# Order of the second-layer bias load, and pacing of the last batch's sends, in a routed expert kernel

**Profile.** The page is one execution under the profiler, slowest core; times in us unless marked ns, Lnnn a source line. Parts: engine busy times, 40 slices in busy tenths (PEclk is TensorE's granted clock), DMA queues, the critical chain, the costliest instruction groups (busy, mean ns, idle before and its releaser), DMA issues.

```text
span 362.2 us, 8730 instructions
## 1 busy us (share of the span) xinstructions
PE 334.4 (92%) x2648; PEld 272.5 (75%) x2648; DVE 258.6 (71%) x720; ACT 189.2 (52%) x333; POOL 119.5 (33%) x124
## 2 busy tenths in 40 slices
PE   7999999999998693976999999999999999999980
PEld 4556777677677492864888888989898998989870
DVE  5167999899898597287897666757677676757670
ACT  2589979979979351431444333345454343535220
POOL 5025211741735601174233333232313132242322
PEclk9999999999999877896999999999999999999996
DMA  7998954956882218333234432333333243433312
GB/s 228 371 323 265 304 161 157 275 195 216 271 253 60 91 51 184 32 104 66 38 61 60 60 54 37 47 51 54 49 58 45 47 54 53 60 45 51 40 20 29
DMA packets 51113, 41.82 MB, mean 115 GB/s; under 512 B 28542, under 2 KB 46527, under 8 KB 50943
## 3 DMA queue, kind: packets, MB, share of 16 engines
q1 hardware_dynamic: 40798, 27.36, 27.9%
q0 software_dynamic: 7872, 11.77, 17.6%
q10 hardware_dynamic: 2400, 2.13, 1.8%
HBM read 22.28 MB, written 13.86 MB: 100 GB/s over the span
## 4 chain that ended last, share of the span: by engine, by line
PE 84%; issue 5%; ACT 5%; DMA 1%; SPq 1%; POOLq 1%; POOL 0%; DVE 0%; ACTq 0%; DVEq 0%
PE o_ps L796 29%; PE s_ps L778 16%; PE t_ps L778 15%; PE s_ps L643 7%; PE o_ps L665 5%; PE proj L605 4%; PE proj L630 3%; PE proj L680 2%; PE proj L613 2%; PE t_ps L653 1%; DMA w1l<-WvB 1%; ACT w1h L937 1%; ACT w1l L930 1%; ACT w2h L937 1%; ACT probsT L918 1%
## 5 line engine op out<-in xcount | busy, mean ns | idle before, releaser
L547 POOL DMA_INDIRECT out<-y,xm x39 | 60.9, 1563 | 135.3 <-DVE y L1710 128.9
L1052 ACT ACTIVATE g<-s_ps,b_sb,down 128x256 f32<-128x256 f32 (+1 forms) x100 | 45.6, 519 | 91.0 <-PE s_ps L778 76.9
L796 PE MATMUL o_ps<-w2h,gl 128*128 x312 | 85.9, 275 | 2.0 <-issue 2.0
L796 PE MATMUL o_ps<-w2h,gh 128*128 x312 | 86.0, 276 | 1.5 <-issue 1.5
L796 PE MATMUL o_ps<-w2l,gh 128*128 x312 | 86.0, 276 | 1.5 <-issue 1.5
L1674 DVE TENSOR_SCALAR gh<-g,up 128x512 f16<-128x512 f32 x78 | 38.0, 488 | 43.0 <-ACT g L1052 35.8
L1052 ACT ACTIVATE g<-t_ps,b_sb,down 128x256 f32<-128x256 f32 (+1 forms) x92 | 42.7, 525 | 43.4 <-PE t_ps L778 36.7
L1676 DVE SCALAR_TENSOR_TENSOR gl<-g,up,gh 128x512 f16<-128x512 f32 x78 | 58.6, 752 | 2.8
L778 PE MATMUL s_ps<-xT,w1h 128*128 128x256 f16 (+1 forms) x400 | 53.2, 260 | 5.6 <-issue 5.6
L778 PE MATMUL t_ps<-xT,w1h 128*128 128x256 f16 (+1 forms) x368 | 50.4, 261 | 2.7 <-issue 2.6
L515 POOL DMA_INDIRECT rows<-send,place x32 | 33.8, 1056 | 33.7 <-DVE place L1376 25.4
(11 more groups left out here) (226 smaller groups left out, 494.1 us busy)
## 6 DMA issues: line engine op xcount, KB each, us to landing
staged<-W2T SPq DMA_DIRECT2D x8, 1024.0 KB, 7.7
staged<-W1T SPq DMA_DIRECT2D x7, 1024.0 KB, 4.9
rows<-send POOLq DMA_DIRECT2D x8, 260.0 KB, 4.2
x_own<-x SPq DMA_DIRECT2D x2, 512.0 KB, 4.7
w2l<-W1T SPq DMA_DIRECT2D x1, 1024.0 KB, 10.3
out<-x_own ACTq DMA_DIRECT2D x2, 512.0 KB, 6.9
b_sb<-b SPq DMA_DIRECT2D x1, 1024.0 KB, 6.3
out<-y,xm POOLq DMA_INDIRECT x39
```

What stands on the lines that cost most here:

```text
L547: pool.indirect_dma_start(out=out, out_offset=bass.IndirectOffsetOnAxis(ap=xm[:, t % MB, r, META - 1:META].bitcast(I32), axis=0), in_=y2[: ...
L796: i = nc.tensor.matmul(y_ps[n % 2][:, 0:D], l[:, t % 2, m, r * P:(r + 1) * P], w[:, bass.ds(e, 1), m * D:(m + 1) * D].rearrange("p a n -> ...
L1052: i = nc.scalar.activation(g[:, m, 0:width(t)], h_ps[group % 4][:, at:at + width(t)], ACT.Gelu, bias=b1_sb[:, bass.ds(e, 1), m:m + 1].rear ...
```

**Old kernel.**

- time, median of 3 runs: 363.58 us (362.84 to 365.61)
- profiled execution, its own time: 363.97 us
- its span: 362.2 us
- TensorE busy: 334.4 us, 92%
- VectorE busy: 258.6 us, 71%
- ScalarE busy: 189.2 us, 52%
- GpSimd busy: 119.5 us, 33%
- chain that ended last: PE 84%, issue 5%, ACT 5%

**Reference program.**

```python
def _L0_ffn_ref(x, Wr, W1, b1, W2, b2):
    B, S, H, M, E, K = (4, 512, 256, 1024, 8, 2)
    logits = jnp.einsum('bsh,eh->bse', x, Wr)
    probs = jax.nn.softmax(logits, axis=-1)
    top_v, top_i = jax.lax.top_k(probs, K)
    top_v = top_v / jnp.sum(top_v, axis=-1, keepdims=True)
    out = jnp.zeros_like(x)
    for e in range(E):
        w_e = jnp.sum(jnp.where(top_i == e, top_v, 0.0), axis=-1)
        h = jnp.einsum('bsh,mh->bsm', x, W1[e]) + b1[e]
        h = jax.nn.gelu(h, approximate=False)
        y = jnp.einsum('bsm,hm->bsh', h, W2[e]) + b2[e]
        out = out + y * w_e[..., None]
    return out
x = x + _L0_xattn_ref(_layernorm(x, axis=-1), ctx_768, Wq, bq, Wk, bk, Wv, bv)
x = x + _L0_ffn_ref(_layernorm(x, axis=-1), Wr, W1, b1, W2, b2)
```

**Modification.** SyncE loads the rows of tile 2 (`load_rows(MINI)`) before it waits for the staging memory and loads the second-layer biases, instead of after. GpSimd sends the last batch's rows in four groups of two; ahead of each group but the first it waits until all sends before it have landed. The scatter of tile 1 moves from behind all eight sends to behind the first four.

```diff
@@ SyncE @@
             load_rows(0)
             load_rows(1)
 
+            sp.wait_ge(tables_ready, 2)
+            sp.wait_ge(sent[0], 16 * QT * 4)
+            load_rows(MINI)
             sp.wait_ge(low_ready, UNITS - 1)
             sp.dma_start(b2_sb[:], b2.partition_broadcast(P)).then_inc(b2_in, 16)
-            sp.wait_ge(tables_ready, 2)
-            sp.wait_ge(sent[0], 16 * QT * 4)
-            for t in range(MINI, FIRST_LATE):
+            for t in range(MINI + 1, FIRST_LATE):
                 load_rows(t)
@@ GpSimd @@
             scatter(0)
-            send_rows(B - 1, 0)
-            send_rows(B - 1, 1)
-            for t in range(1, FIRST_LATE):
+            for k in range(2):
+                for q in range(0, QT, 2):
+                    if k or q:
+                        landed = 2 * QT * ((B - 1) // 2) + QT * k + q
+                        pool.wait_ge(sent[(B - 1) % 2], 16 * landed)
+                    send_rows(B - 1, k, range(q, q + 2))
+                if k == 0:
+                    scatter(1)
+            for t in range(2, FIRST_LATE):
                 scatter(t)
```

**After the run.** The kernel now needs 3.6% less time.

| | before | after |
|---|---|---|
| time, median of 10 runs each | 364.40 us (362.84 to 366.48) | 351.26 us (350.83 to 354.34) |
| ratio, 95% interval | | 0.9643 (0.9612 to 0.9675) |
| profiled execution, its own time | 363.97 us | 352.75 us |
| its span | 362.2 us | 351.0 us |
| TensorE busy | 334.4 us, 92% | 331.2 us, 94% |

The kernel is 13.1 us faster; the kernel before was timed again beside it, which is why its median differs a little from the 363.58 us of three runs. In the profiled executions all that precedes the change runs 1.56 us later after than before (TensorE transposes the last batch's rows at 133.31 instead of 131.75 us in the chain of waits), so 1.56 us has to be added to a gain that is read as the difference of two start times.

A forecast was written before the change was run, and what follows sets the result against it. The prediction took TensorE to bound the kernel around the change. Its terms, 5.6 + 2.2 + 4 - 2 = 9.8 us saved, gave about 353.5 us, range 348 to 360.

The forecast's parts named there:

- The gap ahead of tile 2: Before tile 2's first matmul on TensorE: 5.57 us wait for late rows; loading them first removes 5.6 us plus 2.2 slow clock.
- finds quieter queues: SyncE's load of tile 2's rows: issued near 130.5 instead of 133.82, ahead of the biases, it should land before 137.
- Pauses between the sends: TensorE in tile 2's second layer, during the last batch's eight sends: sending in twos saves 4 of 7.5 us.
- Tile 4's rows: Load waits for tile 0's scatter, issued at 146 and unmoved; TensorE, now early, may wait 2 us there.
- The way to a slower kernel: Pauses fail, send train stretches from 10 to 17 us, delaying scatters and loads: 366 us; chance 0.04 of over 1% slower.

**Why the prediction was right, and where its terms were off.**

**The time.** Forecast were 353.5 us, 348 to 360 (the terms sum to 9.8 us, which from 363.58 gives 353.8); measured 351.26 us. The main cause of the gain is that two separate stalls of TensorE at the start of the expert stage are gone: the wait for tile 2's rows, and the stutter of TensorE during the last batch's sends, where it let one or two matmuls go at a time. The new load order alone took the kernel from 365.0 to 356.5 us; the sends in twos alone took it to 358.9; together they are worth 13.1 us of 364.4. That the forecast came within 2.3 us is in part luck: the stutter was counted 4.4 us too low, slow clock included, and the loss against it 1.7 us too low, for a reason that was not the real one.

**The gap ahead of tile 2 was the wait for its rows, and would cost 7.8 us with the slow clock.** Right, in cause and size. Before, TensorE stood still for 5.57 us and then ran 24 matmuls in 5.30 us at half clock (granted 0.50, the 1.2 GHz level); after, no gap and no slow clock. With the load order alone, tile 3 began 8.3 us earlier. The load was forecast to be issued at 130.5 and was issued at 130.86 there.

**"With the rows ahead, the load is issued near 130.5, finds quieter queues."** Two reasons in one sentence, of which the second brings the gain in time. A kernel that issued the rows at 133.83, as late as before (133.82) but ahead of the biases, took 351.47 us, as fast as the changed one; TensorE waited 1.95 us instead of 5.57, and its clock held. The earlier issue ended these 1.95 us too, but a limit on VectorE, below, took them back. From issue to TensorE's start the load took 8.7 us behind the biases and 5.5 us ahead of them. This agrees with the Trainium skill, page "DMA: Bandwidth & Descriptors", section "Queues, rings and completion order": on each DMA engine, descriptors are consumed in the order of their ring.

**Pauses between the sends would save 4 of the 7.5 us of the stutter.** That pauses help held, the size was too small: this is one mis-sized term. The pauses did not leave part of a stutter that was there; with them it did not begin. All 7.5 us of the stutter went (tile 2's second layer took 6.0 us instead of 12.8, and the 0.8 above the undisturbed 5.2 are mostly a wait of another kind, below), and the 0.9 us of slow clock behind it came on top (24 matmuls took 3.52 us where 2.62 is the full pace). Of the 7.5 us, 5.0 were gaps, and most of the rest came from matmuls at a lowered clock (granted 0.50 from 167 to 170 us). The three waits are what did it: without them, all else as changed, the kernel took 356.7 us and stuttered. Moving the sends earlier alone moved the stutter along (sends from 148.5, gaps from 155.3 to 161.3 us, where before they stood from 160.3 to 167.1 with sends from 154.3), and the earlier scatter of tile 1 made no difference.

**Tile 4's rows, held up by tile 0's scatter, would cost 2 us.** This step failed. Their load was issued at 152.83 us, and TensorE came to them at 156.60 without a wait. Counted with the 3.27 us that the load of tile 6's rows took, which is an estimate, they landed near 156.1. A loss of another kind came instead: VectorE became the limit, from tile 2's second layer on. TensorE waited 0.46, 0.67 and 0.82 us for its results, and the load of tile 6's rows was issued only at 177.04, after the last table of routing, and landed 3.27 us later. From tile 3 to tile 6 that makes 35.1 us where three undisturbed steps of 10.48 take 31.4, so 3.7 us lost where 2 were foreseen elsewhere. The sum with the measured terms, 8.3 + 7.5 + 0.9 - 3.7 = 13.0, compares with 12.8 us between the spans of the two profiled executions, once the 1.56 us are counted by which the second ran later before the change acts. The other 0.2 us are tile 6's first 24 matmuls, which took 2.81 instead of 2.62 us.

**The way to a slower kernel: the stutter stays and a longer train of sends delays all behind it.** It did not come. The train grew from 10.1 to 14.9 us (17 were assumed), but no gap was left in it. Where it can come was shown by a kernel with batch 2's sends in twos as well: its stutter of 3.3 us went, but the pow behind the sends on GpSimd ended 18.2 instead of 12.1 us after the first send, TensorE waited 6.75 us for the rows normalized with it, and the kernel took 0.979 of the time before, where the changed one takes 0.964. Behind the last batch's sends GpSimd has only scatters, and TensorE waited for none of them.

**What stays open** is how the sends make the other engines stutter. Before, TensorE let one or two matmuls go every 0.7 or 1.4 us, and ScalarE stood still for 6.1 us before its next activation, though the inputs of both were ready (the profile books these waits as issue and, on a kernel of one core, as remote):

```profile
163.68 1.02 ACT L1052 ACTIVATE g<-t_ps,b_sb,down 128x256 f32<-128x256 f32 x2 [6.09 <-remote]
```

A supply of instructions that the sends slow down would fit. The Trainium skill, page "Runtime: NRT & Kernel Launch", section "Instruction fetch mechanics", says that each sequencer fetches its next block of instructions over a DMA queue of its own; no run here shows that this is what waits. Nor is the number of sends in flight shown to be the cause: in the kernel with its only wait after the fourth send, these four had landed by then, the wait was empty, and the stutter, begun before the fifth send, went on (356.4 us). No run varies how long the waits or the groups are, so which of the two ends the stutter is not shown.

**What to carry to other kernels.**

Look at what stands ahead of an urgent load in its DMA queue: a big transfer that is needed later belongs behind it, and that mattered more here than issuing the load some 3 us sooner. Gaps booked as issue on TensorE, while GpSimd issues a train of indirect DMAs, can be a cost of the train: here three waits between its parts, 3.9 us in all, ended them. Before adding such waits, look at what GpSimd does next, and how soon another engine needs it.

**What the runs showed of the hardware.**

- Eight indirect DMAs of 128 rows, one every 1.27 us or so, made TensorE and ScalarE stand still with their inputs ready; TensorE's gaps began 6 to 8 us after the first send and ended 1 to 3 us after the last was issued. Two waits of 1.7 to 1.8 us and one of 0.4 within the train ended them entirely. On VectorE little shows: 0.81 us ahead of tile 2's first result before, 0.23 us after.
- The transposed load of 256 rows landed 3.27 us after its issue when SyncE had issued nothing in the 13 us before (tile 6's, after). Beside a store of 0.5 MB but ahead of the biases, TensorE could start 5.5 us after its issue (133.83 to 139.34); beside the store and behind the 1 MB of biases, 8.7 us (133.82 to 142.51).
- A gap of 5.57 us on TensorE was followed by 24 matmuls in 5.30 us, half the full pace, at a granted clock of 0.50; after a gap of 1.95 us (rows loaded late, but ahead of the biases) the same 24 took 2.81 us.
